# Softmax of the first attention: maxima subtracted by VectorE on the way out of the accumulator, exponential by ScalarE from the buffer of the probabilities

### What is the reference?

```python
var = jnp.mean(jnp.square(hidden_states), axis=-1, keepdims=True)
normed = hidden_states * jax.lax.rsqrt(var + EPS) * norm_w
q = split_heads(normed @ wq)              # 16 heads of 64
k = split_heads(key_value_states @ wk)
v = split_heads(key_value_states @ wv)
scores = jnp.einsum('bhqd,bhkd->bhqk', q, k)
attn = jax.nn.softmax(scores.astype(jnp.float32), axis=-1).astype(scores.dtype)
ctx = jnp.einsum('bhqk,bhkd->bhqd', attn, v)
attn_out = ctx.transpose(0, 2, 1, 3).reshape(b, q_len, N_HEADS * D_KV) @ wo
return hidden_states + attn_out
```

### Which lines change?

The product and the transposes that subtracted the maxima of the first attention are gone from TensorE, and the split and the copy of the maxima with them. For each of the four score tiles of a turn VectorE reduces the maxima and then adds the negated maxima, one per head, to the scores, from the accumulator into `prob`; that frees the region. ScalarE takes the exponential in place in `prob`. The maxima have a buffer of their own. The stages `s0` and `exp0` of these engines are now placed tile by tile, the lists of all engines are in a new order, and `ROOMY` names other stages. The "first" and "last" lists change likewise and are left out here, as are renamed arguments of the helpers.

```diff
-    **each_tiles("s0", "big"), **each("max0", "small"), **each_tiles("sub0", "more s0"), **each_tiles("p0T", "big"),
+    **each_tiles("s0", "big"), **each_tiles("p0T", "big"),
...
 ORDER "loop"
-        "tensor": ("fold_k_1 y1T_1 h1_0 h1_1 xnT_1 s0_0 f1_0 max0_0 x2T_0 sub0_0 s2_0 s0_1 f1_1 max0_1 p2T_0 x2T_1 sub0_1 s2_1 "
-                   "fold_v_0 fold_v_1 p2T_1 p0T_0 o2_0 o2_1 ctx1 q3T_0 p0T_1 q3T_1 s3_0 o0_0 s3_1 max3_0 o0_1 st3_0 x1T_0 max3_1 "
-                   "q1_0 st3_1 pv3_0 x1T_1 s1_0 pv3_1 q1_1 at3_0 at3_1 s1_1 max1_0 a3T_0 a3T_1 w3_0 st1_0 max1_1 w3_1 st1_1 pv1_0 "
-                   "ctx3 pv1_1 y3T_0 y3T_1 xnT_0+ at1_0 ctxT+ h3_0 at1_1 h3_1 f3_0 fold_k_0+ f3_1 y1T_0+"),
-        "vector": ("fold_k_0 y1T_1 fold_k_1 xnT_1 mask s0_0 f1_0 stats4- s2_0 s0_1 f1_1 sums0_0 s2_1 sums0_1 rsum2 o2_0 o2_1 ctx1 "
-                   "s3_0 s3_1 o0_0 max3_0 o0_1 x1T_0 max3_1 s1_0 at3_0 at3_1 s1_1 squares+ w3_0 max1_1 w3_1 stats3 xn+ ctx3 y3T_0 "
-                   "y3T_1 at1_0 xnT_0+ at1_1 stats1 f3_0 f3_1 y1T_0+"),
-        "scalar": ("y1T_1 fold_k_1 h1_0 h1_1 max0_0 x2T_0 sub0_0 s2_0 max0_1 p2T_0 x2T_1 sub0_1 s2_1 fold_v_0 fold_v_1 p2T_1 p0T_0 "
-                   "q3T_0 p0T_1 q3T_1 norm4- st3_00 st3_01 q1_0 st3_10 st3_11 pv3_0 x1T_1 pv3_1 q1_1 max1_0 a3T_0 a3T_1 squares+ "
-                   "st1_00 st1_01 st1_10 st1_11 norm3 pv1_0 y3T_0 pv1_1 y3T_1 ctxT+ h3_0 h3_1 norm1 fold_k_0+ y1T_0+"),
-        "gpsimd": ("sums0_0 sums0_1 key_blocks1 stats4- norm4- x3_bias xn+ stats3 norm3 stats1 key_blocks3 norm1"),
+        "tensor": ("fold_k_0 fold_k_1 y1T_0 f3_1- xnT_1 y1T_1 h1_0 s0_0 h1_1 s0_1 f1_0 f1_1 fold_v_1 x2T_1 x2T_0 s2_1 s2_0 "
+                   "fold_v_0 p2T_0 p2T_1 p0T_0 o2_0 ctx1 o2_1 q3T_0 p0T_1 q3T_1 s3_0 o0_0 s3_1 max3_0 o0_1 st3_0 x1T_0 max3_1 q1_0 "
+                   "st3_1 x1T_1 pv3_0 s1_0 pv3_1 q1_1 at3_0 at3_1 s1_1 a3T_0 max1_0 a3T_1 w3_0 st1_0 max1_1 w3_1 st1_1 ctx3 pv1_0 "
+                   "pv1_1 y3T_0 y3T_1 xnT_0+ at1_0 ctxT+ h3_0 at1_1 h3_1 f3_0"),
+        "vector": ("fold_k_0 y1T_0 fold_k_1 xnT_1 f3_1- y1T_1 s0_00 s0_01 s0_10 s0_11 f1_0 f1_1 sums0_0 s2_0 s2_1 sums0_1 rsum2 "
+                   "o2_0 o2_1 ctx1 s3_0 o0_0 mask stats4- max3_0 s3_1 o0_1 x1T_0 max3_1 s1_0 at3_0 at3_1 s1_1 squares+ w3_0 max1_1 "
+                   "w3_1 stats3 ctx3 xn+ y3T_0 y3T_1 at1_0 at1_1 xnT_0+ stats1 f3_0"),
+        "scalar": ("y1T_0 fold_k_1 y1T_1 h1_0 h1_1 exp0_00 exp0_01 exp0_10 x2T_1 x2T_0 fold_v_1 exp0_11 s2_1 s2_0 p2T_0 fold_v_0 "
+                   "p2T_1 p0T_0 q3T_0 p0T_1 q3T_1 norm4- st3_00 st3_01 q1_0 st3_10 x1T_1 st3_11 pv3_0 pv3_1 q1_1 a3T_0 max1_0 "
+                   "a3T_1 squares+ st1_00 st1_01 st1_10 st1_11 norm3 pv1_0 y3T_0 pv1_1 y3T_1 h3_0 ctxT+ h3_1 norm1 fold_k_0+"),
+        "gpsimd": ("norm1- sums0_0 sums0_1 stats4- norm4- key_blocks1 x3_bias xn+ stats3 norm3 stats1 key_blocks3"),
...
-        nmax = {l: sb("nmax" + l, [P, G, TILES * HEADS]) for l in "13"}
+        nmax = {l: sb("nmax" + l, [P, G, TILES * HEADS]) for l in "013"}
...
-        nmax_ready = {l: sem("nmax_ready" + l) for l in "013"}
+        nmax_ready = {l: sem("nmax_ready" + l) for l in "13"}
+        exps_ready = sem("exps_ready")
...
-                def exps0(g):
-                    for t in TS:
-                        b = burst("sub0", g, t)
-                        act.wait_ge(written[b.region], b.is_written())
-                        act.activation(prob[:, g, t, :], psum[b.region][:, :], ACT.Exp).then_inc(drained[b.region], 1)
+                def exps0(g, t):
+                    b = burst("s0", g, t)
+                    act.wait_ge(drained[b.region], b.is_drained())
+                    act.activation(prob[:, g, t, :], prob[:, g, t, :], ACT.Exp).then_inc(exps_ready, 1)
...
-                         **of_each("sub0", exps0), **of_each("p0T", probabilities_T), **of_each("s2", exps2), **of_each("p2T", prob2_T)}
+                         **{"exp0_%d%d" % (g, t): (lambda g=g, t=t: exps0(g, t)) for g in SEQS for t in TS},
+                         **of_each("p0T", probabilities_T), **of_each("s2", exps2), **of_each("p2T", prob2_T)}
...
-                for l, buf in (("0", "1"), ("1", "1"), ("3", "3")):
+                for l, buf in (("1", "1"), ("3", "3")):
...
-                def maxima0(g):
-                    region_max(("s0", g, 0), "1", g, 0)
-                    link(region_max(("s0", g, 1), "1", g, 1)[0])
-                    max_split("0", "1", g, "p (t s a) -> p t s a")
+                def less_max0(g, t):
+                    ins, free = region_max(("s0", g, t), "0", g, t)
+                    link(ins)
+                    ps, _, _ = opened(("s0", g, t))
+                    dve.tensor_tensor(out=prob[:, g, t, :].rearrange("p (h k) -> p h k", k=KL),
+                                      in0=ps[:, :].rearrange("p (h k) -> p h k", k=KL),
+                                      in1=nmax["0"][:, g, t * HEADS:(t + 1) * HEADS].unsqueeze(2).broadcast_to([P, HEADS, KL]),
+                                      op=ALU.add).then_inc(free, 1)
...
                 def sums0(g):
...
-                        b = burst("s0", g, t)
-                        dve.wait_ge(drained[b.region], b.is_drained())
+                        dve.wait_ge(exps_ready, (turn * G + g) * TILES + t + 1)
...
-                         **of_each("s0", maxima0), **of_each("max0", lambda g: drain_maxT("0", "1", g)), **of_each("sums0", sums0),
+                         **{"s0_%d%d" % (g, t): (lambda g=g, t=t: less_max0(g, t)) for g in SEQS for t in TS}, **of_each("sums0", sums0),
...
-                def less_max0(g):
-                    ready(("max0", g, 0))
-                    for t in TS:
-                        b = burst("sub0", g, t)
-                        for c in range(0, HEADS, 8):
-                            last = mm(psum[b.region][:, c * KL:(c + 8) * KL], nmaxT["1"][:, g, t * P:(t + 1) * P], spread[:, c:c + 8, :],
-                                      start=False, stop=True, skip_group_check=True)
-                        last.then_inc(written[b.region], 1)
...
-                         **of_each("s0", scores0), **of_each("max0", lambda g: transpose_maxima("0", "1", g, turn)),
-                         **of_each("sub0", less_max0), **of_each("p0T", probabilities_T), **of_each("o0", output0),
+                         **of_each("s0", scores0),
+                         **of_each("p0T", probabilities_T), **of_each("o0", output0),
```

More of the change, by code:

```diff
@@ L133 @@
 ROOMY = {
-    "first": ("at1_0 at1_1 ctx3 l3_full o0_0 o0_1 pv1_0 q1_0 x1T_0").split(),
-    "loop": ("at3_1 ctx3 f3_0 max0_1 max3_0 pv1_1 pv3_1 q3T_0 xnT_0 y3T_1").split(),
-    "last": ("a3T_0 f1_0 f1_1 f3_0 p2T_1 pv3_1 s2_0 w3_0 w3_1 x2T_1 y1T_1 y3T_0 y3T_1").split(),
+    "first": ("at1_0 at1_1 ctx3 ctxT l3_rep l3_small_t o0_1 pv1_0 pv1_1 q1_0").split(),
+    "loop": ("at1_0 at1_1 at3_1 f1_0 f3_0 p2T_0 pv1_0 pv1_1 q1_1 q3T_0 s2_1 x2T_1 xnT_1 y3T_1").split(),
+    "last": ("a3T_1 at3_0 f1_0 f3_1 p2T_0 pv3_0 q3T_0 s2_1 w3_0 y1T_1 y3T_1").split(),
 }
 FRONT_ITEMS = {*FRONT, *WEIGHTS, "squares", "bias_sums", "xn", "sums0_0", "sums0_1", "mask", "key_blocks1", "key_blocks3",
-               "stats1", "norm1", "st1_00", "st1_01", "st1_10", "st1_11"}
+               "stats1", "norm1", "s0_00", "s0_01", "s0_10", "s0_11", "exp0_00", "exp0_01", "exp0_10", "exp0_11",
+               "st1_00", "st1_01", "st1_10", "st1_11"}
 def passes():
@@ L784, in region_max, with max_split @@
                                              in_=ps[:, :].rearrange("p (h k) -> p h k", k=KL), op=ALU.max, axis=AX.X, negate=True), free
-                def max_split(l, buf, g, order):
-                    of_head = nmax[buf][:, g, :].rearrange(order, t=TILES, s=STACKS)
-                    hi, lo = (nmax_hl[buf][:, g, :, :, 4 * n:4 * n + 4] for n in range(2))
+                def max_split(l, g, order):
+                    of_head = nmax[l][:, g, :].rearrange(order, t=TILES, s=STACKS)
+                    hi, lo = (nmax_hl[l][:, g, :, :, 4 * n:4 * n + 4] for n in range(2))
                     link(dve.tensor_copy(hi.bitcast(f32r), of_head))
                     dve.tensor_tensor(out=lo.bitcast(f32r), in0=of_head, in1=hi, op=ALU.subtract).then_inc(nmax_ready[l], 1)
-                def maxima0(g):
-                    region_max(("s0", g, 0), "1", g, 0)
-                    link(region_max(("s0", g, 1), "1", g, 1)[0])
-                    max_split("0", "1", g, "p (t s a) -> p t s a")
+                def less_max0(g, t):
[6 more added lines that the diff above has]
+                                      op=ALU.add).then_inc(free, 1)
                 def maxima(l, g):
@@ L803, in maxima @@
                     dve.wait_ge(drained[b.region], b.is_drained())
-                    max_split(l, l, g, "p (s t a) -> p t s a")
+                    max_split(l, g, "p (s t a) -> p t s a")
                 def drain_maxT(l, buf, g):
@@ L1151, in values0, with transpose_maxima @@
                     last.then_inc(full, 1)
```

(6 more changed lines are left out.)

### What did one profiled run look like?

The page is one execution under the profiler, slowest core; times in us unless marked ns, Lnnn a source line. Parts: engine busy times, 40 slices in busy tenths (PEclk is TensorE's granted clock), DMA queues, the critical chain, the costliest instruction groups (busy, mean ns, idle before and its releaser), DMA issues.

```text
span 654.5 us, 13834 instructions
## 1 busy us (share of the span) xinstructions
PE 597.4 (91%) x5474; PEld 474.3 (72%) x5474; DVE 404.1 (62%) x1023; ACT 357.1 (55%) x720; POOL 178.4 (27%) x182
## 2 busy tenths in 40 slices
PE   3898899999999999999999999999999999997853
PEld 3766686779686887779686977778686977676543
DVE  2494567476866677476856677586756676562421
ACT  2543366366636667366736666376636665467232
POOL 4030114023150405123241406023331407023032
PEclk9999899999999999999999999999999999999577
DMA  7400000000000000100010000100010000000000
GB/s 219 80 1 18 2 9 1 18 3 1 2 25 18 1 2 1 41 3 1 1 41 3 1 2 1 43 1 1 2 42 3 1 2 12 7 2 2 1 17 16
DMA packets 18624, 10.48 MB, mean 16 GB/s; under 512 B 3328, under 2 KB 17920, under 8 KB 18560
## 3 DMA queue, kind: packets, MB, share of 16 engines
q1 hardware_dynamic: 18560, 9.58, 5.4%
HBM read 7.48 MB, written 2.10 MB: 15 GB/s over the span
## 4 chain that ended last, share of the span: by engine, by line
PE 84%; DVE 5%; ACT 5%; issue 2%; POOL 1%; DMA 1%; POOLq 0%; DVEq 0%; SPq 0%; ACTq 0%
PE ps_big L1165 14%; PE ps_small L1206 8%; PE ps_small L1305 6%; PE ps_big L1238 5%; PE ps_big L1256 5%; PE ps_big L1149 4%; PE ps_big L1197 4%; PE ps_big L1132 4%; PE ps_small L1023 4%; PE ps_big L1305 3%; PE ps_big L1271 3%; PE ps_big L1185 2%; PE ps_small L1271 2%; PE ps_small L1214 1%; ACT probT L586 1%
## 5 line engine op out<-in xcount | busy, mean ns | idle before, releaser
L783 DVE TENSOR_REDUCE nmax<-ps_big 128x16 f32<-128x1024 f32 x96 | 114.6, 1222 | 88.1 <-PE ps_big L1238 67.7
L586 ACT ACTIVATE probT<-ps_big 128x1024 f32<-128x1024 f32 x64 | 62.1, 1021 | 88.3 <-PE ps_big L1260 88.3
L497 POOL TENSOR_TENSOR early<-early,rsum 128x1024 f32<-128x1024 f32 x16 | 44.1, 2754 | 160.6 <-DVE rsum L815 160.6
L597 ACT ACTIVATE hT<-ps_big,cols 128x256 f32<-128x256 f32 x128 | 49.4, 483 | 16.3 <-PE ps_big L1165 16.3
L504 POOL TENSOR_TENSOR rstd<-var,half_power 128x4 f32<-128x4 f32 x24 | 24.4, 1016 | 110.7 <-DVE var L837 110.7
L1206 PE MATMUL ps_small<-fold_v,probT 128*128 128x128 f32 x448 | 53.0, 277 | 0.0
L614 ACT ACTIVATE pre<-pre,shift,rstd 128x128 f32<-128x128 f32 x96 | 39.5, 484 | 24.7 <-POOL shift L505 24.7
L1206 PEld LDWEIGHTS ps_small<-fold_v,probT 128*128 128x128 f32 x448 | 51.1, 192 | 2.3 <-issue 2.3
L493 POOL TENSOR_TENSOR rs<-ms,half_power 128x4 f32<-128x4 f32 x8 | 8.1, 1018 | 143.0 <-DVE ms L762 143.0
L1165 PE MATMUL ps_big<-y_hi,up_hi 128*128 128x256 f32 x128 | 39.1, 306 | 1.7 <-DVEq L861 1.7
L814 DVE TENSOR_REDUCE sums<-early 128x16 f32<-128x1024 f32 x32 | 38.0, 1187 | 1.1 <-DVE x L869 1.1
(11 more groups left out here) (259 smaller groups left out, 1403.3 us busy)
## 6 DMA issues: line engine op xcount, KB each, us to landing
x_in<-x SPq DMA_DIRECT2D x8, 256.0 KB, 2.7
out<-pre SPq DMA_DIRECT2D x8, 256.0 KB, 2.4
early<-L_xattn_wk SPq DMA_DIRECT2D x1, 512.0 KB, 3.7
early<-L_xattn_wq SPq DMA_DIRECT2D x1, 512.0 KB, 4.6
early<-L_xattn_wv SPq DMA_DIRECT2D x1, 512.0 KB, 6.9
early<-L_xattn_wo SPq DMA_DIRECT2D x1, 512.0 KB, 8.3
c_in<-ctx SPq DMA_DIRECT2D x8, 64.0 KB, 2.2
m_in<-mask_Bx1x1xS_if SPq DMA_DIRECT2D x8, 64.0 KB, 3.2
```

What stands on the lines that cost most here:

```text
L497: pool.tensor_tensor(out=prob[:, g, 1, :].rearrange("p (h k) -> p h k", k=KL), in0=prob[:, g, 1, :].rearrange("p (h k) -> p h k", k=KL), i ...
L586: act.activation(probT[l][:, g, 4 * half:4 * half + 4, :], psum[b.region][:, :].rearrange("p (c q) -> p c q", q=QL), ACT.Exp, scale=scale) ...
L597: last = act.activation(hT[:, g, c, :], psum[b.region][:, c * QL:(c + 1) * QL], ACT.Gelu if l == "1" else ACT.Relu, bias=col(("b1_c%d" if ...
L783: return dve.tensor_reduce(out=nmax[l][:, g, part * HEADS:(part + 1) * HEADS], in_=ps[:, :].rearrange("p (h k) -> p h k", k=KL), op=ALU.ma ...
```

### How long did it take before?

| what | value |
|---|---|
| time, median of 3 runs | 656.07 us (656.01 to 657.92) |
| profiled execution: time / span | 656.31 us / 654.5 us |
| TensorE busy | 597.4 us (91%) |
| VectorE busy | 404.1 us (62%) |
| ScalarE busy | 357.1 us (55%) |
| GpSimd busy | 178.4 us (27%) |
| TensorE in the chain that ended last | 84% |
| VectorE / ScalarE in that chain | 5% / 5% |
| mean granted TensorE clock | 0.973 of full speed |

### Faster or slower?

Faster: a run takes 0.56% less time than it did.

The changed kernel takes 653.78 us (median of 13 runs, 651.30 to 657.25) against 657.85 us (656.00 to 660.68) for the kernel before on the same chips: ratio 0.9944, 95% interval 0.9927 to 0.9961. It is faster by 0.4 to 0.7%; 3.1% had been forecast at the centre, 1.7% at the slow end of the range.

A forecast was written before the change was run, and what follows sets the result against it. The prediction took TensorE, busy 91% of the span, to bound the kernel where the change acts. From 656.1 us it took 21.8 us of removed TensorE work and added 2 us of new waiting: 636 us, range 630 to 645 us.

The forecast's parts named there:

- Removed: TensorE, first attention: four products 0.99 us and two transposes 0.37 us per sequence, 21.8 us over 16 sequences, nearly all on the path.
- Added on VectorE: VectorE at the score tiles: 32 operations of 128x1024, about 1.2 us each, 38 us in all, off the path as a whole.
- New waiting: TensorE around the four score tiles: 0.3 us per turn allowed, 2 us in all, the new order covering most of VectorE's backlog.
- The way to the other side: VectorE's backlog behind four tiles delays sums and second softmax; at 4 us per turn 666 us; chance of slower 0.05.

### Why was the prediction right in direction and wrong in size?

**Main cause.** Two terms of the sum failed, by about 8 us each. The TensorE work that the change removes was not worth its length; in the order of before, where this was isolated, it filled time in which TensorE would have waited for VectorE and ScalarE. And VectorE's new operation cost about 10 us where 2 us had been allowed. With the new operation cut to 64 of its 1,024 columns the changed kernel took 643.95 us. That is 13.9 us under the 657.85 us of before, with 21.8 us of TensorE work gone, so 7.9 us of it bought nothing; in the new order the waits that took it were read in the trace and not isolated. At full width the kernel took 653.78 us, 9.8 us more (10.9 us by the ratios to the kernel before, 0.9944 and 0.9779). What is left is a gain of 4.1 us.

In the order of before the removed work was worth less still. With the subtraction of the maxima simply left out of the kernel before (same order, same rotation of the accumulator's large regions, nothing added on VectorE) the kernel took 657.11 us against 657.96 us, ratio 0.998 (0.9959 to 1.0000): 21.8 us of TensorE work bought about 1 us. Its repeated turn gained 0.76 us of 2.72 us. The start and the end of its profiled execution gave that back, at a lower granted clock (0.957 on the mean against 0.973), so the turn is the better measure of the work and the total holds other things too.

**What bounds the kernel.** The prediction took TensorE for the bound, by 91% busy and by a chain that hardly left it. The figures were right, the step from them to the price of the work was not. The chain names what ran last, not what would have run last without it. In the kernel before, the transposes of the maxima ran while VectorE made the feed-forward sum, and the four products ran while ScalarE copied that sum's transpose; the wait for the sum showed as 0.26 us and the one for the copy not at all. With the subtraction left out they were 0.65 and 0.47 us at the first sequence of a turn, 0.54 and 0.47 us at the second.

The trace of the kernel before had this in it. Its chain at the place of the subtraction (start, length, what):

```profile
237.33 0.43 DVE x L869
...
237.90 0.41 PE ps_small L1023 x2
238.31 1.00 PE ps_big L1185 x4
239.31 0.41 PE ps_small L1313 x2
```

The chain leaves TensorE here for VectorE's sum (L869). The transposes of the first attention's maxima (L1158, at 237.20) are not in it, so their 0.37 us could buy nothing; the prediction had taken that length from a row of another attention. The four products (L1185) are in it. But the copy for which the next product (L1313) also waits is ScalarE's:

```profile
238.35 0.38 ACT L550 ACTIVATE xT<-ps_small 128x256 f32<-128x256 f32 x1 [0.29 <-PE ps_small L1023]
```

It ends at 238.73, 0.58 us before 239.31. An estimate from these rows is 0.5 to 0.6 us for each sequence; measured were 0.46 us, not 1.36 us.

**Removed: 21.8 us, nearly all of it on the path.** This is the first step that failed. The length, 0.99 + 0.37 us per sequence, was no mistake; what it bought was. (TensorE's busy time fell by only 10.8 us, but matmul rows overlap and grow at the lower clock, so that is no measure of it.) In the repeated turn 2.72 us were removed and 0.69 us won. With the old order and nothing added it was 0.76 us. With the new order and VectorE's operation cut to 64 columns it was 1.72 us, so the new order recovers about 1 us of what the old one loses.

**Added on VectorE: 1.2 us each, 38 us in all.** Right: 1225 ns, 39.2 us in all. VectorE's busy time rose by 28.7 us to 432.8 us, where 435 was said. The Trainium skill, page "VectorE: DVE Perf Modes", section "Why PSUM operands drop a tier", caps an operation with an operand in the accumulator at 1x for float32. The trace fits: 1225 ns for 1,024 columns from there, against 1161 ns for the like operation from the buffer.

**New waiting: 0.3 us per turn, 2 us in all.** This is the second step that failed, by its size. VectorE works on a tile for 2.4 us, and of the three large regions one goes to hidden-layer products between the tiles; so the fourth tile waits for the region of the second and starts 0.82 us late. With the operation cut to 64 of 1,024 columns the turn fell from 72.23 to 71.20 us and the kernel to 643.95 us, so the full width costs 1.03 us per turn and some 10 us in all, the start of the kernel included. The prediction had set 10 us of VectorE against 5.7 us of scores, but did not follow which region each tile needs.

**The start of the kernel.** It was not looked at. There the same operation costs 2.6 us between the first and the second transpose of the context (62.39 against 59.81 us with the operation cut). TensorE stands 2.78 us for VectorE's normalisation, and after that the clock is at half. With the operation cut it still stood 2.17 us there, and the clock was 0.54 and then 0.78 in the second and third of the windows below, so the operation lengthens this stretch and is not its only cause. Windows of the changed kernel (length, busy us of TensorE, its weight loads, VectorE, ScalarE and GpSimd, then granted clock, DMA share, GB/s):

```profile
35.00:40.00 5.00, 2.22 (x14) 1.08 (x10) 4.93 (x7) 2.08 (x2) 2.12 (x1) 0.96 0.00 0
40.00:45.00 5.00, 3.60 (x23) 2.88 (x22) 2.58 (x5) 2.99 (x3) 0.63 (x1) 0.50 0.00 0
45.00:50.00 5.00, 5.00 (x26) 5.00 (x25) 4.82 (x6) 0.00 (x0) 2.75 (x1) 0.51 0.01 3
```

In the kernel before TensorE was busy 3.79 us of the first of these windows, and the clock stayed at 1.00 in all three. A clock of 0.50 is the lower of the two levels, 1.2 GHz. The Trainium skill, page "TensorE: Matmul & The Clock Gate", section "What's actually happening", says that "the default state is throttled, and activity releases the throttle"; these rows agree.

**The way to the other side.** It was said that VectorE's backlog could cost 4 us per turn and end at 666 us. The mechanism is real: with the new operations in the old order a turn took 78.3 us and the kernel 694.87 us. The new order is what keeps it from happening; it puts the feed-forward products of both sequences behind the last score tile. So the direction came out right by the new order, which the prediction had counted on, and by what two misses of 8 us each left over from a forecast gain of 20 us. No step of the prediction gives the 4 us that remained.

**What stays open.** In the new order, with the operation narrow, the turn is 71.20 us, and 72.92 less 2.72 would be 70.20 us. Two waits that the kernel before lacks remain in the trace: 0.39 us for ScalarE's copy of the values and 0.27 us for a low part that VectorE writes late, with 0.7 and 0.4 us to the next start. They were read, not isolated. What the new order does by itself was not measured without the new operations. Nor was it isolated how much of the 2.77 us won behind the last transpose of the context is due to the new "last" list.

### What carries over to other kernels?

Before a removal on the busiest engine is priced at its length, ask what the instruction behind it also waits for, and when that wait ends. Take the later of that moment and the start of the removed piece: the gain is at most the time from there to the old end of the piece. The cheapest test is a kernel that only leaves the work out, with the rotation of buffers unchanged. An operation moved to a second engine also lengthens the hold on the buffer it reads: at 2.4 us of VectorE per score tile, that set the pace of a stretch although VectorE was busy only 66% of the span.

### What did the runs show of the hardware?

A shift of a rotation by one region can be dear beyond its wait. With the subtraction left out and the struck stage's region not replaced, TensorE waited 0.84 us once more per turn. Of the five repeated turns two took 74.8 us, two 74.6 us and one 73.19 us; with the region replaced a turn took 72.16 us. The one turn had the same waits as the others up to the place where their clock fell. In the two of 74.8 us they were followed by a granted clock of 0.64 for three microseconds (0.72 over six), and 16 products took 5.35 us; just before it TensorE was busy 1.44 of 2 us. In those of 74.6 us the clock fell some seven microseconds earlier in the turn, to 0.50 for three microseconds. In the turn of 73.19 us it stayed at 1.00, and the same 16 products took 3.65 us. So the wait cost 1.0 us per turn, and the lower clock, which came in four turns of five, 1.4 to 1.6 us more.
